# A recommender tower with pipelined head steps: the head one slot nearer to its block, and a reordered final block

**Trace summary.** How to read it: one execution, slowest core, us unless ns; L and a number is a source line. 1 busy time by engine, 2 the same in 40 slices (tenths; PEclk the granted TensorE clock), 3 DMA queues, 4 the chain that set the end, 5 groups by cost and what they waited for, 6 DMA issues and landing times.

```text
span 591.8 us, 18223 instructions
## 1 busy us (share of the span) xinstructions
PE 518.1 (88%) x7507; PEld 401.8 (68%) x7507; DVE 357.5 (60%) x583; ACT 299.0 (51%) x704; POOL 403.8 (68%) x420
## 2 busy tenths in 40 slices
PE   1669898989897999799779999899997989899986
PEld 0545576677676777687657777687775776677765
DVE  6666658776664666666437676666664666567400
ACT  1245655555553555545436565546554555556422
POOL 5777777777777777777777777777777777771000
PEclk9998979999998999999879999989998999899998
DMA  7521341424242322415142333315142423213210
GB/s 222 169 63 28 76 81 26 81 40 85 41 80 42 66 58 42 82 27 95 30 75 51 53 71 53 71 28 96 27 88 37 75 47 66 59 30 74 39 32 2
DMA packets 118183, 37.18 MB, mean 63 GB/s; under 512 B 99153, under 2 KB 110033, under 8 KB 117841
## 3 DMA queue, kind: packets, MB, share of 16 engines
q1 hardware_dynamic: 104498, 22.30, 18.3%
q0 software_dynamic: 13312, 13.66, 12.7%
q10 hardware_dynamic: 288, 0.01, 0.0%
HBM read 27.01 MB, written 8.92 MB: 61 GB/s over the span
## 4 chain that ended last, share of the span: by engine, by line
POOL 48%; PE 25%; issue 17%; DVE 5%; ACT 2%; DMA 2%; ACTq 0%; DVEq 0%
POOL rows L424 48%; PE head_ps L541 5%; PE u_ps L476 5%; PE head_ps L519 3%; PE front_ps L452 2%; PE y_ps L493 2%; PE head_ps L549 2%; DMA rows<-in_table,idx_all 2%; PE z_ps L504 2%; PE front_ps L444 1%; PE head_ps L571 1%; PE y_ps L490 1%; DVE rows_n L876 1%; DVE prod L864 1%; DVE items L890 1%
## 5 line engine op out<-in xcount | busy, mean ns | idle before, releaser
L424 POOL DMA_INDIRECT rows<-in_table,idx_all x416 | 403.6, 970 | 131.6 <-issue 125.3
L883 DVE TENSOR_REDUCE y_sum<-y_sq 128x32 f32<-128x1024 f32 x64 | 78.0, 1219 | 83.4 <-ACT y_sq L700 83.4
L476 PE MATMUL u_ps<-pat,rows_n 128*64 128x192 f32 (+4 forms) x1024 | 87.6, 317 | 6.1 <-DVE rows_n L876 6.0
L476 PEld LDWEIGHTS u_ps<-pat,rows_n 128*64 128x64 f32 x1024 | 74.0, 145 | 18.5 <-issue 9.8
L444 PEld LDWEIGHTS front_ps<-eye_sb,rows 128*128 128x128 f32 x208 | 22.8, 147 | 87.6 <-DMA rows<-in_table,idx_all 59.6
L890 DVE TENSOR_TENSOR items<-y_ps,y_inv 128x1024 f32<-128x1024 f32 x64 | 78.4, 1224 | 2.2
L683 ACT ACTIVATE row_std<-row_var,eps_sb 128x8 f32<-128x8 f32 (+1 forms) x64 | 19.2, 300 | 114.8 <-DVE row_var L867 107.2
L700 ACT ACTIVATE y_sq<-y_ps 128x1024 f32<-128x1024 f32 x64 | 65.6, 1024 | 16.8 <-PE y_ps L493 16.3
L444 PE MATMUL front_ps<-eye_sb,rows 128*128 128x128 f32 x208 | 38.7, 301 | 37.0 <-DMA rows<-in_table,idx_all 36.9
L493 PE MATMUL y_ps<-u_sb,ws_g 64*128 64x512 f32 x256 | 67.5, 602 | 0.0
L504 PEld LDWEIGHTS z_ps<-items 128*32 128x32 f32 x4096 | 47.8, 110 | 19.6 <-issue 12.5
(11 more groups left out here) (120 smaller groups left out, 677.0 us busy)
## 6 DMA issues: line engine op xcount, KB each, us to landing
spill<-pair_mem SPq DMA_DIRECT2D x64, 136.0 KB
rows<-in_table,idx_all POOLq DMA_INDIRECT x416
dense_mem<-in_dense SPq DMA_DIRECT2D x4, 512.0 KB, 4.7
dense_sb<-in_dense SPq DMA_DIRECT2D x32, 64.0 KB
packed<-spill SPq DMA_DIRECT2D x64, 30.0 KB
head_mem<-in_wl SPq DMA_DIRECT2D x1, 1280.0 KB
w_sb<-in_w SPq DMA_DIRECT2D x1, 1280.0 KB, 6.5
packed<-spill SPq DMA_DIRECT2D x16, 54.0 KB
```

Source lines behind the costliest of these rows:

```text
L424: pool.indirect_dma_start(rows[h][:, t, :], None, table, bass.IndirectOffsetOnAxis(ap=idx_all[:, at:at + 1], axis=0)).then_inc(gathered[h] ...
L476: ins = nc.tensor.matmul(u_ps[64 * x:64 * x + 64, (lo - b0) * PROJ:(hi - b0) * PROJ], rows_n[:, ch * CHUNK_TILES + t, :], pat[:, t, lo - t ...
L883: V.tensor_reduce(out=y_sum[:], in_=y_sq[:], axis=AX, op=ALU.add).then_inc(y_summed, 1)
```

**Starting point.**

- time, median of 3: 593.11 us
- profiled execution: 593.64 us, its span 591.8 us
- busy in the span: PE 518.1 (88%), VectorE 357.5 (60%), ScalarE 299.0 (51%), GpSimd 403.8 (68%)
- PE busy, granted clock, 535 to 557 us: 20.87 of 22.00 us, 1.00
- DMA share, 563 to 572 us; 572 to 577.3 us: 0.23; 0.00
- granted clock, 572 to 577.3; 577.3 to 580; 580 to 586; 586 to 590 us: 1.00; 0.85; 0.78; 1.00

**Computes.**

```python
e = stack([tbl_n[ids[:, n]] for n in range(26)])          # 2048 x 26 x 64
x = layer_norm(dense @ Wd.T, gd, bd)                      # 2048 x 128
y = layer_norm(einsum('bnd,ed->bne', e, Ws), gs, bs)
y = einsum('bne,pn->bep', y, Wsi)
y = swapaxes(layer_norm(y, gsi, bsi), 1, 2)               # 2048 x 32 x 128
T = concatenate([x[:, None, :], y], axis=1)               # 33 items
Z = einsum('bnd,bmd->bnm', T, T)
z = layer_norm(Z[:, TRIL_I, TRIL_J] @ Wl.T, gl, bl)       # "o" in the kernel: 528 -> 512, 384 used
h = concatenate([z[:, :384], dense], axis=1)              # 384 + 256
h = maximum(h @ W_top1 + b_top1, 0)                       # 512
h = maximum(h @ W_top2 + b_top2, 0)                       # 256
return h @ W_top3
```

**Patch.** The steps of every head move one slot nearer to the end of their block: `o` in slots 2 and 3 of the next block instead of slot 3 and the slot after it, and so on down the head. The preparation of the weights `wl_h`, `wl_l` moves a slot earlier with it. `o` is done in two parts by steps of the packed rows (0 to 2, 3 to 4), and each part waits for its own high and low half. In the final block the dense products of all four chunks of `h1` are issued before its `o`, and eight matmuls whose output nobody reads follow `o`. `h2` waits for the last chunk of `h1` only where it needs it, and `h2` and `yo` signal and wait for each of two parts. SyncE's issues of the repack are put into helpers, in the same order as before.

```diff
 # TensorE
-            head_early = {2: [(2, h1_mm c=0)], 3: [(2, h1_mm c=2)],
-                          0: [(3, h1_mm c=3)], 1: [(3, h2_mm)]}
-            head_late = {3: [(1, o_mm piece 0)], 0: [(2, o_mm piece 1)], 1: [(2, z_turn)],
-                         2: [(2, h1_mm c=1), (3, yo_mm)]}
+            head_early = {1: [(2, h1_mm c=0)], 2: [(2, h1_mm c=2)],
+                          3: [(2, h1_mm c=3)], 0: [(3, h2_mm)]}
+            head_late = {2: [(1, o_mm piece 0)], 3: [(1, o_mm piece 1)], 0: [(2, z_turn)],
+                         1: [(2, h1_mm c=1), (3, yo_mm)]}
 # ScalarE
-            head_early = {1: [(2, o_square)], 2: [(2, z_put)],
-                          3: [(1, packed_high_f part 1), (2, h1_act c=1), (3, yo_copy)]}
-            head_late = {2: [(1, packed_high_f part 0), (2, h1_act c=0)],
-                         3: [(0, sum_put_f), (2, h1_act c=2)],
-                         0: [(3, h1_act c=3)], 1: [(3, h2_act)]}
+            head_early = {0: [(2, o_square)], 1: [(2, z_put)],
+                          2: [(2, h1_act c=1), (3, yo_copy), (1, packed_high_f part 0)]}
+            head_late = {1: [(2, h1_act c=0)],
+                         2: [(1, packed_high_f part 1), (2, h1_act c=2)],
+                         3: [(0, sum_put_f), (2, h1_act c=3)], 0: [(3, h2_act)]}
 # VectorE
-            head_early = {3: [(1, packed_low_f)], 1: [(2, o_scale)]}
+            head_early = {2: [(1, packed_low_f part 0)], 3: [(1, packed_low_f part 1)],
+                          0: [(2, o_scale)]}
...
 # TensorE
             def o_mm(i, o, piece):
                 if piece == 0:
-                    pe.wait_ge(packed_low, 4 * i + 2 * o + 2)
...
+                steps = range(STEPS)[pack_parts[piece]]          # (0, 1, 2), (3, 4)
+                pe.wait_ge(packed_high, 4 * i + (2 * o + piece + 1))
+                for st in steps:
+                    nc.tensor.matmul(o_ps, packed_h[:, st, :], wl_h[:, st, :], start=(st == 0), stop=False)
+                    nc.tensor.matmul(o_ps, packed_h[:, st, :], wl_l[:, st, :], start=False, stop=False)
+                pe.wait_ge(packed_low, 4 * i + (2 * o + piece + 1))
+                for st in steps:
+                    ins = nc.tensor.matmul(o_ps, packed_l[:, st, :], wl_h[:, st, :], start=False, stop=(st == LAST))
                 if piece == 1:
                     ins.then_inc(o_done, 1)
+                    if is_final(i, o):
+                        keep_warm()
+            def keep_warm():
+                for n in range(WARM):                            # WARM = 8
+                    nc.tensor.matmul(y_ps[:, n % 2, :], wl_h[:, 0, 0:P], wl_h[:, 0, :], start=True, stop=True)
...
+            def dense_wait(i, o):
+                wait(pe, h2_relu, 4 * i + 2 * o)
+                pe.wait_ge(head_in[o % 2], 32 * i + 32 * (o // 2 + 1))
...
+            def h1_dense_final():                                # between the two groups of head_rest
+                dense_wait(FINAL // 2, FINAL % 2)
+                for c in range(4):
+                    h1_part(FINAL % 2, c, range(D_CH), fresh=(c < 2))
...
             def h2_mm(i, o):
-                pe.wait_ge(h1_relu, 8 * i + 4 * (o + 1))
+                pe.wait_ge(h1_relu, 8 * i + (4 * o + 3))
                 for c in range(H2_CH):
                     for m in range(4):
+                        if c == 0 and m == 3:
+                            pe.wait_ge(h1_relu, 8 * i + 4 * (o + 1))
                         ins = nc.tensor.matmul(h2_place(c), ...)
-                ins.then_inc(h2_done, 1)
+                    ins.then_inc(h2_done, 1)
             def yo_mm(i, o):
-                pe.wait_ge(h2_relu, 2 * i + (o + 1))
                 for m in range(H2_CH):
+                    pe.wait_ge(h2_relu, 4 * i + (2 * o + m + 1))
                     ins = nc.tensor.matmul(yo_place, w3_sb[:, m:m + 1], h2_sb[:, m, :], ...)
```

More of the change, by code:

```diff
@@ L62 @@
 BLK_SLOTS = HALF // UNIT
-O_FIRST = 9
+FINAL = BLOCKS - 1
+WARM = 8
 def tile_first(t):
@@ L307, in prepares, with is_final @@
             return isinstance(i, int) and i < 2
+        def is_final(i, o):
+            return isinstance(i, int) and 2 * i + o == FINAL
         def h1_place(c):
@@ L332, in head_slots, with head_rest @@
                     step(i, o)
-        def head_rest(early, late):
+        def head_rest(early, late, before_final):
             first = PASSES * SLOTS
-            for group in (range(BLOCKS - 1), range(BLOCKS - 1, BLOCKS)):
+            for group in (range(FINAL), range(FINAL, BLOCKS)):
+                if FINAL in group:
+                    before_final()
                 for t in range(first, first + 3 * BLK_SLOTS):
@@ L343, in head_rest, with room, store_pairs, load_pairs @@
                                 step(k // 2, k % 2)
+        def room(k):
+            return spill[k % 2, :, :, 0:HALF]
+        def store_pairs(eng, k, j):
+            eng.dma_start(room(k)[:, :, UNIT * j:UNIT * j + UNIT].rearrange("q p n -> p q n"),
+                          pairs[k % 2][32 * j:32 * j + 32]).then_inc(spilled, 16)
+        def load_pairs(eng, k, at):
+            if at < len(PIECES):
+                p0, n, q0, nq, step0, row0 = PIECES[at]
+                dst = packed[row0:row0 + n, step0:step0 + nq, :]
+                src = room(k)[1 + q0:1 + q0 + nq, p0:p0 + n].rearrange("q p n -> p q n")
+            elif at < len(PIECES) + len(CORNERS):
+                p0, q0, n, row0 = CORNERS[at - len(PIECES)]
+                dst, src = packed[row0:row0 + 4 * n, LAST, :], room(k)[1 + q0:5 + q0, p0:p0 + n, :]
+            else:
+                row0, q = ((0, 0), (PROJ, ITEMS - 1))[at - len(PIECES) - len(CORNERS)]
+                dst, src = packed[row0:row0 + PROJ, LAST, :], room(k)[q]
+            eng.dma_start(dst, src).then_inc(repacked, 16)
+        pack_parts = (slice(0, 3), slice(3, STEPS))
         @block.sync
@@ L387, in repack @@
                 wait(sp, packed_low, 2 * k)
-                room = spill[k % 2, :, :, 0:HALF]
                 for j in range(4):
-                    sp.dma_start(room[:, :, UNIT * j:UNIT * j + UNIT].rearrange("q p n -> p q n"),
-                                 pairs[k % 2][32 * j:32 * j + 32]).then_inc(spilled, 16)
+                    store_pairs(sp, k, j)
                 sp.wait_ge(spilled, 64 * k + 64)
[L393 to L401, removed]
+                for n in range(PACK_DMAS):
+                    load_pairs(sp, k, n)
                 wait(sp, h1_done, 4 * k - 4)
@@ L510, in o_mm @@
                 if piece == 0:
-                    pe.wait_ge(packed_low, 4 * i + 2 * o + 2)
                     wait(pe, zn_done, 2 * i + o)
[L513 to L519, removed]
+                    wait(pe, yo_copied, FINAL if is_final(i, o) else 2 * i + (o - 1))
+                steps = range(STEPS)[pack_parts[piece]]
[6 more added lines that the diff above has]
+                    ins = nc.tensor.matmul(o_ps, packed_l[:, st, :], wl_h[:, st, :], start=False, stop=(st == LAST))
                 if piece == 1:
                     ins.then_inc(o_done, 1)
+                    if is_final(i, o):
[3 more added lines that the diff above has]
+                    nc.tensor.matmul(y_ps[:, n % 2, :], wl_h[:, 0, 0:P], wl_h[:, 0, :], start=True, stop=True)
             def z_turn(i, o):
@@ L527, in z_turn, with h1_part @@
                 ins.then_inc(z_turned, 1)
+            def h1_part(o, c, parts, fresh=True):
+                for n in parts:
+                    m = (n + Z_CH) % (Z_CH + D_CH)
+                    x = z_sb[:, m, :] if m < Z_CH else dense_sb[o % 2][:, m - Z_CH, :]
+                    ins = nc.tensor.matmul(h1_place(c), w1_sb[:, m, c * P:(c + 1) * P], x,
+                                           start=(n == 0 and fresh), stop=(n == Z_CH + D_CH - 1), skip_group_check=True)
+                return ins
@@ L529, in h1_mm @@
+            def dense_wait(i, o):
+                wait(pe, h2_relu, 4 * i + 2 * o)
+                pe.wait_ge(head_in[o % 2], 32 * i + 32 * (o // 2 + 1))
+                if isinstance(i, int) and 2 * i + o == 0:
+                    pe.wait_ge(xs_done, X_CHUNKS)
+            def h1_dense_final():
+                dense_wait(FINAL // 2, FINAL % 2)
+                for c in range(4):
+                    h1_part(FINAL % 2, c, range(D_CH), fresh=(c < 2))
             def h1_mm(i, o, c):
-                if c == 0:
-                    wait(pe, h2_relu, 2 * i + o)
-                    pe.wait_ge(head_in[o % 2], 32 * i + 32 * (o // 2 + 1))
+                if c == 0 and not is_final(i, o):
+                    dense_wait(i, o)
@@ L534, in h1_mm @@
                 elif c > 1:
                     pe.wait_ge(h1_relu, 8 * i + (4 * o + c - 1))
[L536 to L542, removed]
@@ L543, in h1_mm @@
-                ins.then_inc(h1_done, 1)
+                if not is_final(i, o):
+                    h1_part(o, c, range(D_CH))
+                if c == 0:
+                    pe.wait_ge(zn_done, 2 * i + (o + 1))
```

(48 more changed lines are left out.)

**Predicted.** Up to about 535 us the kernel was taken as bound by GpSimd, so only the end could move. Terms +0.5 - 2.7 - 0.8 + 1.2 gave about -1.8 us; predicted 591.0 us, 588.3 to 593.3 in 8 cases of 10.

**Outcome.** Change in run time: -0.40%.

The changed kernel took 589.72 us (median of 15 runs) beside 592.39 us for the kernel before: ratio 0.9960, 95% interval 0.9944 to 0.9976. The profiled execution has a span of 590.2 us (before 591.8 us).

A forecast was written before the change was run, and what follows sets the result against it.

The forecast's parts named there:

- GpSimd sets the pace up to 535 us: Main loop: 416 gathers, 403.6 us busy, 125.3 us between issues, some 6 us waiting for buffers; moving head steps gains nothing.
- Dense products ahead of the final `o` cost 0.5 us: Final block: their input loads last, near 572 us; sixteen records take about 2 us, `o` starts near 574, not 573.51.
- The head of block 14 hides behind the repack: After the loop: head shortened some 2.7 us, mostly hidden because the final block waits for its repack anyway.
- Slot 62 loses 1 to 1.5 us: Last slots: block 14's `packed_h` now precedes y_sq on ScalarE, with the repack landing near 546 us; counted as +1.2 us.
- Behind `o`, 2.7 us from the first layer and 0.8 us from the other two: Final block: 24 h1 records at the better rate plus faster transpose save 2.7 us; two-part second and third layers 0.8 us.
- The strongest way to the other side: Repack wait grows to 4 us in both last slots, delaying the final spill as much: about 594 us; no separate chance.

**Why the time came out as predicted, and where a step did not.**

The forecast was 591.0 us from 593.11 us, 2.1 us less (its terms add up to 1.8 us less); measured were 589.72 beside 592.39 us, 2.7 us less by the medians and 2.4 us by the ratio of 0.9960 (0.9944 to 0.9976). The total came out, in part by luck. One of its terms was mis-sized by a factor of three, and the change holds parts that work against each other. The stages that the sum counted gave less in the traces than the sum: +1.62 us at the dense products, -2.53 and -1.15 us behind `o`, +1.42 us in the last slots and -0.25 us around the spill make -0.89 us.

**The main cause.** What makes the kernel faster is that `o`, the second layer and the output layer are done in two parts, with a wait of their own for each. With only these parts, the head steps in their old slots, the dense products of the final block in their old place and no fillers, the kernel took 589.66 us beside 593.35 us, ratio 0.9938 (0.9921 to 0.9955); the whole change, timed on the same chip, took 591.25 us, ratio 0.9954 (0.9932 to 0.9976). The intervals overlap, so the parts alone are shown to be as good as the whole, not better. In the trace they give 0.83 us between `packed_h` and `o` (1.48 to 0.65 us), 1.15 us from the last chunk of the first layer to the output copy (3.82 to 2.67 us), and 0.89 us ahead of `packed_h` (8.71 to 7.82 us after the first packed load), since on ScalarE it stands right behind the output copy of block 14, which has the same two layers ahead of it. Another 1.24 us of that execution's gain is a clock that did not fall; whether the parts or chance kept it up is not shown. How the 2.87 us divide between `o` and the other layers is read from these stretches; no run took them apart, and none left the parts out and kept the rest of the change.

**GpSimd sets the pace up to 535 us: right.** The gathers take 404.5 us busy and 126.2 us between issues (before 403.6 and 125.3), so moving head steps bought nothing there. The remaining 6 us of idle time, which the prediction put down to waiting for buffers, is another thing for the most part: in the kernel before, 5.1 us of it is a single wait for the table of indices (`idx_all`), and 1.2 us are waits for buffers.

**Dense products ahead of the final `o` cost 0.5 us: the step that failed.** Their input lands last, near 572 us, as forecast (572.05 us). But the step counted 2 us for sixteen records, their time at the full clock, while in the changed kernel TensorE waited 3.08 us for the load, the granted clock fell to 0.50 (1.2 GHz), and the records took 3.10 us, in a second profile 3.75 us; the first matmuls of `o` were slow too. From the first packed load to the square of `o` it took 15.62 us instead of 14.00 us (6.89 + 4.30 + 4.43 and 8.71 + 1.48 + 3.81), 1.6 us more, not 0.5. This is also why the earlier `packed_h`, 1.82 us sooner, brought nothing: `o` no longer waited for it. With the dense products put back behind `o`, the kernel took 586.86 us beside 592.01 us (0.9929, 0.9898 to 0.9959), and the end from the last z products on 28.02 instead of 31.01 us. With the dense load issued ahead of the packed loads instead, it took 586.46 us (0.9911, 0.9878 to 0.9944) and the end 26.96 us: the products then fill a wait. So their order on TensorE was sound, and the order of the loads made it costly. The moved head steps had a share in it: with them back in their old slots and the dense products still ahead of `o`, TensorE waited 0.85 instead of 3.08 us for the load, the sixteen records took 2.02 us at the full clock, and the end took 29.43 us, 0.5 us more than the 28.92 us with only the two-part steps. From the last transposes to the output copy the changed kernel took 49.95 and 50.34 us in its two profiles; undoing the order of the dense products alone gave 46.65 us, undoing the shift alone 46.94 us, undoing both (and the fillers) 46.44 us. So in these traces it is the two together that cost, with one profile of each of the three kernels.

By the chain 2.21 us passed between the last issue of this load of two times 64 KB and its landing (569.85 to 572.05 us). The Trainium skill, "DMA: Bandwidth & Descriptors", section "Anatomy of one DMA — SWDGE (gpsimd) path", in the table of where the roughly 2 us of fixed cost of a transfer issued by GpSimd go, puts most of that time in the confirmation of the last write. This load was issued by SyncE; the trace agrees in size, and no run here shows how its 2.21 us divide.

**The head of block 14 hides behind the repack: half right.** The prediction had the final block wait for its repack whatever the head before it did. But the kernel before did not start `packed_h` when the rows landed: it started at 572.03 us, right behind the output copy of block 14 at 571.86 us. With the shorter head it starts 6.8 to 7.0 us after the first packed load, and then ScalarE waits for the load itself. The shift could have given that 0.9 us beyond the parts, had `o` not waited for the dense load.

**Slot 62 loses 1 to 1.5 us: right, if a little less in some profiles.** ScalarE waited 1.19 us there for the packed rows, in front of the copy and the square that the slot depends on. From the last group's transposes to the last z products the three profiles with the old slots have 17.52 us, all five with the new slots 18.30 to 18.94 us, 0.8 to 1.4 us more. With the old slots and everything else as changed the kernel took 588.15 us beside 592.01 us (0.9938, 0.9919 to 0.9956): the shift does not carry the gain.

**Behind `o`, 2.7 us from the first layer and 0.8 us from the other two: right in size, but the clock is unexplained.** The first layer takes 2.53 us less and the rest 1.15 us less. The prediction counted fewer records at the full clock and gave no reason why the clock would stay up. The first layer's gain is 1.29 us of records taken away (5.45 to 4.16 us at the full clock) and 1.24 us of a clock that stayed up (6.69 to 5.45 us), and the fillers (the eight matmuls whose output nobody reads) are not shown to be what holds it: with the parts alone and no filler it stayed up too, and without the fillers but all else as changed it fell (24 records in 4.57 us) after having stayed up at the dense products. That kernel took 590.39 us beside 592.01 us (0.9975, 0.9953 to 0.9997), not distinguishable from the whole change. What the fillers are worth stays open.

**The strongest way to the other side**, a wait for the repack of 4 us in the last slots, did not come: it was 1.19 us in slot 62 and none in slot 63.

**What stays open.** From the last transposes on, the two traces differ by 0.9 us (+1.42 - 2.31), their spans by 1.6 us (591.8 and 590.2), and 2.4 to 2.7 us were measured. The other 0.7 us of the two spans lie ahead of the last transposes (538.91 and 538.17 us): the changed kernel started them 2.45 us after its last gather had started, the kernel before 4.18 us, while that gather itself started 1.0 us later (535.72 and 534.73 us). The changed kernel's second profile has 3.40 us, and kernels with the old slots 2.43 and 2.44 us, so this is not shown to belong to the change; and over all profiles the last gather starts anywhere from 531.86 to 535.72 us. Nor is it known how often the clock falls at the dense products: both profiled executions of the changed kernel had it.

**What to carry to other kernels.**

When work is moved ahead of a wait, look at what lands last: an operation put in front of the critical one makes its own input critical, so its load has to move ahead too (here 31.01 to 26.96 us of the end by the order of two loads). Splitting a wait so that each consumer waits for the part it reads costs no work and gave 0.8 to 1.2 us at each place where the chain passed through it. Undo the parts of a combined change one by one: here one part was as good as the whole, and two others, put together, lengthened the end by 3.5 to 3.9 us in the traces.

**What the runs showed of the hardware.**

TensorE's clock fell to 1.2 GHz (granted 0.50) in some executions of the same tail and not in others. In the changed kernel it fell in or right after a wait of 3.08 us (16 dense records in 3.10 and 3.75 us), while the kernel without fillers came out of a wait of 3.04 us in the same place at the full clock (2.02 us) and lost it behind a later one of 1.96 us; the kernel before waited 1.96 us in that later place too and lost it (granted 0.50 from 579.24 us), and the kernel with only the two-part steps waited 1.96 us there and kept it. So in these traces the length of a wait alone does not say whether the clock falls. The Trainium skill, "TensorE: Matmul & The Clock Gate", "Part 1: The HAM clock gate", states that the clock depends on how busy TensorE has lately been and that the number of slow matmuls varies between runs of one kernel. The falls inside or behind waits agree with the first, and the 3.10 and 3.75 us of the same sixteen records with the second.

Two loads of 64 KB each, issued while the spill was in flight, took nothing from it that the traces show: the chain waited 3.42 us for the spill behind its last issue, and in the two profiles of the changed kernel, without these loads beside it, 3.09 and 3.42 us. `o` started 3.64 us sooner behind `packed_h` (4.30 to 0.66 us).
